# An attention block and a six-node cell: the prologue rebuilt, the cell's weights made node by node, an eighth paired step

## Chip, cores and metric

One NeuronCore of a Trainium2 chip runs the kernel. The metric is the device time of one execution, in microseconds.

## What is computed

The block is a pre-norm transformer layer on x of 4 sequences x 1024 tokens x 128, in f32. Attention has 16 heads of 8; the cell has 6 nodes, each with 8 heads of 16 and two chained projections for queries, keys and values.

```python
x = x + attention(layernorm(x))          # 16 heads, dk = 8, with biases
n[-1] = layernorm(x)
for c in range(6):                       # nsrc = min(c + 1, 5)
    q = ew[c,0] * (n[c-1] @ We[eq] + be[eq])
    k = ew[c,1] * (n[c-nsrc] @ We[ek] + be[ek])
    v = ew[c,2] * (n[c-nsrc+nsrc//2] @ We[ev] + be[ev])
    o = softmax((q @ Wq[c])(k @ Wk[c])^T / 4) (v @ Wv[c]) @ Wo[c]   # 8 heads of 16
    n[c] = act_w[c] * o + q
x = x + layernorm(n[5]) * g + b
```

## The kernel before

The work is 32 steps of 8 heads over 1024x1024 scores: 8 steps of attention (two halves of the heads for each sequence) and 24 of the cell (6 nodes, 4 sequences). Each step needs a first pass that takes the row maxima of its scores (TensorE into `ring`, VectorE reduces) and a second that takes scores minus maxima (TensorE into `sc`), exponentials (ScalarE into `probs`) and the product with the values (TensorE into `acc`). The maxima run 24 slots of 32 ahead: iteration g computes the scores of step g, the maxima of steps g and g+1, and the projections of step g+2, with loads issued by SyncE in a fixed order. Queries and keys are split into three bf16 parts, stored, and loaded again as stacked rows; in a paired step two heads share TensorE's rows, at 0 and at 64, with whole tiles of 128 columns, and otherwise a score is made of four column tiles of 32. Before iteration -1, the first with maxima, the prologue (iteration -2 and a list of jobs on `ring`) normalises and turns all four sequences and makes the weight sets of attention and of all six nodes.

Of the kernel before, what the change touches and what calls it, by code (L numbers as in the profile page):

```python
# [29 lines left out]
D = 128  # L30
# [12 lines left out]
PAIRED = 2 * B - 1  # L43
# [11 lines left out]
AT_END_T, AT_END_B, AT_END_O = (20, 20, 27), 29, 31  # L55
LEAD = 24
# [50 lines left out]

def carries(g):

    return 0 <= g - 1 < STEPS  # L110
# [28 lines left out]
def projections(g, n):  # L139

    at = [("k", AT_K)] * has_proj(g) + [("q1", AT_Q1)] * has_q1(g) + [("q", AT_Q)] * has_proj(g) + [("v", AT_V)] * has_max(g)
    apart = int(paired(g) and paired(g + 1))
    return [(kind, half) for kind, slot in at for half in range(2) if n == slot + half * apart]


def sc_uses(g):

    uses = []
    for n in range(SLOTS):
        scores = [("s", 4 * n + j) for j in range(GROUP)] if has_b(g) else []  # L150
        uses += maximum_rows(g, n) + scores[:2] + projections(g, n) + scores[2:]
    return uses
# [23 lines left out]
def per_iteration(g):  # L176
# [13 lines left out]
        "loads": 16 * (3 * (has_proj(g) and g > G0) + 2 * has_max(g) + 2 * carries(g)),  # L190
# [54 lines left out]
def preln_attention_cell(nc, x, Wq, bq, Wk, bk, Wv, bv, Wo, bo, ew, act_w, We, be, fWq, fWk, fWv, fWo, ln_g, ln_b, out):  # L245
    EDGES = edges()
    N_EDGES = We.shape[0]
# [18 lines left out]
    rdens = dram("rdens", [2 * GROUP, S])  # L266
    mrows = dram("mrows", [2, 3, GROUP, S], BF16)
    negs = dram("negs", [3, 2, S], BF16)

    with ExitStack() as ctx:  # L270
# [6 lines left out]
        def sem(name):  # L277
# [40 lines left out]
        shift = sb("shift", [128, D])  # L318
        end_rden = sb("end_rden", [128, 4, 4, GROUP, 1])
# [10 lines left out]

        raw = probs[:, :, :, :].rearrange("p a b c -> p (a b c)")[:, 0:(4 + N_EDGES + 4 * NODES) * D].rearrange(
            "p (m d) -> p m d", d=D)

        def we_raw(c, w):
            return raw[:, 4 + EDGES[c][w], :]

        def w_raw(c, w):
            return raw[:, 4 + N_EDGES + NODES * w + c, :]
        prep = v_sb[:, :, :, :, :].rearrange("p a b c d -> p (a b c d)")
        half_q = q_aug[:, 1, :, :].rearrange("p a b -> p (a b)").bitcast(F32)  # L340
        half_k = k_aug[:, 1, :, :].rearrange("p a b -> p (a b)").bitcast(F32)
        st_a = half_q[:, 0:SETS * A_COLS].rearrange("p (s c) -> p s c", s=SETS)
        st_o = half_q[:, SETS * A_COLS:SETS * A_COLS + 2 * O_COLS].rearrange("p (s c) -> p s c", s=2)
        st_v = half_k[:, 0:SETS * D].rearrange("p (s c) -> p s c", s=SETS)

        st_z = half_k[:, SETS * D:SETS * D + NODES * 2].rearrange("p (s c) -> p s c", s=NODES)
        x_in = [ctx_t[:, b // 2, b % 2, :].rearrange("p (k d) -> p k d", k=NB) for b in range(B)]
        x_out = [rden_b[:, 0, :], rden_b[:, 1, :], node_t[:, :], rest_t[:, :]]

        at_we, at_wo, at_woc, at_small, at_brow, at_be = 0, 1536, 1664, 2176, 2304, 3072  # L350
        we_t = prep[:, at_we:at_we + 2 * NODES * D].rearrange("p (c w d) -> p c w d", w=2, d=D)
        wo_t = prep[:, at_wo:at_wo + D]
        wo_c = prep[:, at_woc:at_woc + 2 * D].rearrange("p (t a e) -> p t a e", t=2, e=DH)
        small = prep[:, at_small:at_small + 64]
        ew_b, aw_b = small[:, 0:3 * NODES], small[:, 18:18 + NODES]
        bes = small[:, 24:24 + 2 * NODES]
        bvo = small[:, 42:44]
        ones2 = small[:, 44:46]
        ones_col, one = ones2[:, 0:1], ones2[0:1, 0:1]
        brow = prep[0:1, at_brow:at_brow + 4 * D].rearrange("p (w h c) -> p w h c", w=2, h=2)  # L360
        be_rows = prep[0:20, at_be:at_be + D]
# [5 lines left out]
        def end_bank(what, n):  # L367
# [4 lines left out]
        names = """prep_in1 prep_in2 prep_x_stored prep_ln prep_jobs prep_evac prep_stored prep_zero prep_cleared  # L372
            prep_id prep_x prep_x_rest prep_norm prep_step ones_set consts
# [5 lines left out]
            end_gain end_done end_stored tok_stored tok_step var_ready sd_done rstd_done xhat_done xt_stored final_step final_stored""".split()  # L379
# [84 lines left out]
        def input_loaded(eng, b):  # L464

            if b:
                eng.wait_ge(s["prep_x_rest"], 16 * (B - 1))
            else:
                eng.wait_ge(s["prep_x"], 16)

        def flat(region):
            return region.rearrange("p a b -> p (a b)")

        JOBS = [("wt", w) for w in range(3)] + [("bcol", 0), ("x_t", 0), ("xhat_t", 0)]
        FIRST_JOBS = len(JOBS)
        JOBS += [("x_t", 1), ("xhat_t", 1), ("wo_t", 0), ("be", 0)]
        JOBS += [(kind, c) for c in range(NODES) for kind in ("wek_t", "wev_t")] + [("bo", 0)]
        JOBS += [("cols", c) for c in range(NODES)] + [("wo_c", t) for t in range(2)]  # L480
        JOBS += [(kind, c) for c in range(NODES) for kind in ("wkk", "wvv")]
        JOBS += [(kind, b) for b in (2, 3) for kind in ("x_t", "xhat_t")]
        job_at = {j: n for n, j in enumerate(JOBS)}

        def job_banks(n):

            return {2 * (n % 2), 2 * (n % 2) + 1} if JOBS[n][0] in ("x_t", "xhat_t") else {n % 4}

        def job_place(n):
            bank = min(job_banks(n))  # L490
            return ring[:, bank // 2], ring[:, bank // 2, bank % 2, 0:D]

        def job_after(n):

            kind, i = JOBS[n]
            reads = {"bo": ("wo_t", 0), "wkk": ("wek_t", i), "wvv": ("wev_t", i), "cols": ("be", 0)}
            if kind == "wo_c" and i == 1:
                reads["wo_c"] = ("bo", 0)
            before = [m for m in range(n) if job_banks(m) & job_banks(n)]
            if kind in reads:  # L500
                before.append(job_at[reads[kind]])
            return max(before, default=-1) + 1

        N_IN1 = 3 + 4
        N_IN2 = 1 + 7 + 5
        N_STORED1 = 6
        N_STORED = 5


        @block.sync  # L510
        def _(sp):

            def load(dst, src, part):
                sp.dma_start(dst, src).then_inc(s[f"prep_in{part}"], 16)  # L514

            def x_store(b, what):

                sp.wait_ge(s["prep_evac"], job_at[what, b] + 1)
                dst, m = (resid[2 * b], 2 * b) if what == "x_t" else (xt[b], 2 * b + 1)
                sp.dma_start(dst, x_out[m % 4]).then_inc(s["prep_x_stored"], 16)  # L520

            for b in range(B):
                sp.dma_start(x_in[b], x[b].rearrange("(k p) d -> p k d", p=128)).then_inc(s["prep_x_rest" if b else "prep_x"], 16)
                if b == 0:
                    for n, w in enumerate((Wq, Wk, Wv)):
                        load(raw[:, n, :], w, 1)
                    sp.wait_ge(s["prep_zero"], 1)
                    for w, bias in enumerate((bq, bk)):
                        for h in range(2):
                            load(brow[:, w, h, :].rearrange("p (a e) -> p a e", e=DH)[:, :, 0:8],  # L530
                                 bias[64 * h:64 * h + 64].rearrange("(o a e) -> o a e", o=1, e=8), 1)
            x_store(0, "x_t")
            x_store(0, "xhat_t")
            for h in range(2):
                sp.dma_start(set_a[h], st_a[:, h, :]).then_inc(s["prep_x_stored"], 16)
                sp.dma_start(set_v[h], st_v[:, h, :]).then_inc(s["prep_x_stored"], 16)
            sp.wait_ge(s["prep_x_stored"], 16 * N_STORED1)

            def second_part():

                x_store(1, "x_t")
                x_store(1, "xhat_t")
                sp.wait_ge(s["prep_step"], 3)
                sp.wait_ge(s["prep_evac"], job_at["wvv", NODES - 1] + 1)
                sp.dma_start(set_a[2:].rearrange("s p c -> p s c"), st_a[:, 2:, :]).then_inc(s["prep_stored"], 16)
                sp.dma_start(set_v[2:].rearrange("s p c -> p s c"), st_v[:, 2:, :]).then_inc(s["prep_stored"], 16)
                sp.dma_start(set_o[0:2].rearrange("s p c -> p s c"), st_o).then_inc(s["prep_stored"], 16)
                sp.dma_start(set_o[2:, :, 0:D].rearrange("c p d -> p c d"),
                             raw[:, 4 + N_EDGES + 3 * NODES:4 + N_EDGES + 4 * NODES, :]).then_inc(s["prep_stored"], 16)
                sp.dma_start(set_o[2:, :, D:].rearrange("c p w -> p c w"), st_z).then_inc(s["prep_stored"], 16)  # L550
                sp.wait_ge(s["prep_x_stored"], 16 * (N_STORED1 + 2))
# [113 lines left out]
            def body(g, pair):  # L665
# [57 lines left out]
                if g == G0:  # L723
                    loads_after(g, pair)
# [706 lines left out]
```

## Time and profile before

| | |
|---|---|
| Time, median of 3 runs | 3167.01 us (3163.59 to 3168.01) |
| Profiled execution | 3161.86 us, span 3160.1 us |
| PE busy | 3025.7 us (96%) |
| DVE busy | 2571.8 us (81%), of it 2048 maxima of 1220 ns |
| ACT busy | 2378.9 us (75%), of it 4096 exponentials of 602 ns |
| POOL busy | 803.0 us (25%) |
| First maxima | 97 us from the start of the span |

PE is the TensorE matmul, DVE is VectorE, ACT is ScalarE, POOL is GpSimd, SP is SyncE, which issues the transfers. Busy shares are averages over stages. In the chain of waits a line says when a piece of the path begins, how long it is, and whose it is. Times within the trace are counted from the start of the span.

### The profile page before, as it was taken

Reading aid. Unit: us, or ns where it says so; the run is one execution under the profiler, and the core shown is the slowest. Engines: PE = TensorE matmul, PEld = TensorE weight load, DVE = VectorE, ACT = ScalarE, POOL = GpSimd, SP = SyncE. Lnnn points to the kernel's source line nnn. Section 1 sums busy time; section 2 is a strip of 40 time slices with the busy share of each in tenths; the row PEclk is TensorE's granted clock in tenths of the full one; section 3 lists DMA queues with packets and bytes.
Section 4 is the critical chain, followed back from the end, with each engine's and each line's share of the span. In section 5 each row is a group of like instructions: output and inputs, shape, how many; then the busy total and the mean of one; then the engine's idle time right before and its main releaser. Section 6 shows DMA issues by size and latency. Waiting matters only on the chain.

```text
span 3160.1 us, 86642 instructions
## 1 busy us (share of the span) xinstructions
PE 3025.7 (96%) x37369; PEld 1241.8 (39%) x37369; DVE 2571.8 (81%) x2488; ACT 2378.9 (75%) x4611; POOL 803.0 (25%) x688
## 2 busy tenths in 40 slices
PE   4799999999999999999999999999999999999997
PEld 3122222223444444444444444444444444444432
DVE  7789888888887888888888888888878888878882
ACT  0088888887777777777777777877777877777776
POOL 1212232313223122222112222112222112222212
PEclk7599999999999999999999999999999999999999
DMA  5412332354443553443453453554453544444401
GB/s 158 126 54 66 87 91 72 87 114 94 98 84 95 105 106 88 91 99 95 98 107 85 89 102 89 104 107 88 92 97 91 102 107 91 101 84 101 73 24 36
DMA packets 165466, 290.50 MB, mean 92 GB/s; under 512 B 36319, under 2 KB 66675, under 8 KB 164934
## 3 DMA queue, kind: packets, MB, share of 16 engines
q1 hardware_dynamic: 165084, 284.97, 40.7%
q8 instruction: 293, 4.80, 0.7%
q14 instruction: 89, 0.73, 0.1%
HBM read 192.62 MB, written 92.24 MB: 90 GB/s over the span
## 4 chain that ended last, share of the span: by engine, by line
PE 86%; ACT 4%; DVE 4%; issue 2%; SPq 2%; DMA 1%; POOL 1%; ACTq 0%; POOLq 0%; DVEq 0%
PE acc L912 27%; PE sc L880 26%; PE ring L892 22%; PE sc L851 5%; ACT probs L1046 4%; DVE mx L1403 3%; PE sc L848 2%; PE ring L861 2%; POOL xhat L1156 0%; DMA xt<-rest_t 0%; ACT ctx_t L1087 0%; PE ring L871 0%; SPq L514 0%; PE sc L833 0%; DMA res_sb<-resid 0%
## 5 line engine op out<-in xcount | busy, mean ns | idle before, releaser
L1403 DVE TENSOR_REDUCE mx<-ring 128x1 f32<-128x1024 f32 x2048 | 2428.5, 1220 | 482.0 <-PE ring L892 472.3
L1046 ACT ACTIVATE probs<-sc 128x512 f32<-128x512 f32 x4096 | 2150.5, 602 | 546.3 <-PE sc L880 541.7
L892 PE MATMUL ring<-k_aug,q_aug 96*32 96x512 bf16 (+1 forms) x13696 | 1587.5, 382 | 27.8 <-DVE mx L1403 18.4
L880 PE MATMUL sc<-q_aug,k_aug 99*32 99x512 bf16 (+1 forms) x13696 | 1555.0, 381 | 36.4 <-ACT probs L1046 22.2
L912 PE MATMUL acc<-probs,v_sb 128*32 128x512 f32 x8192 | 1079.6, 595 | 5.0 <-ACT ctx_t L1087 3.5
L880 PEld LDWEIGHTS sc<-q_aug,k_aug 99*32 99x32 bf16 (+1 forms) x13696 | 435.2, 95 | 895.9 <-ACT probs L1046 508.8
L892 PEld LDWEIGHTS ring<-k_aug,q_aug 96*32 96x32 bf16 (+1 forms) x13696 | 435.6, 96 | 555.7 <-DVE mx L1403 280.5
L455 POOL CAST msp<-mx 128x32 bf16<-128x32 f32 x64 | 13.5, 211 | 1300.5 <-DVE mx L1403 1300.5
L912 PEld LDWEIGHTS acc<-probs,v_sb 128*32 128x32 f32 x8192 | 246.6, 110 | 220.4 <-issue 75.3
L455 POOL CAST ksp<-k 128x1024 bf16<-128x1024 f32 x31 | 32.2, 1038 | 817.3 <-ACT k L1064 789.0
L1128 POOL TENSOR_TENSOR ctx_t<-ctx_t,rden_b 128x2048 f32<-128x2048 f32 x31 | 141.3, 4558 | 48.3 <-DMA rden_b<-rdens 48.3
L1064 ACT ACTIVATE q<-sc,w_a 128x512 f32<-128x512 f32 x110 | 75.6, 687 | 36.4 <-PE sc L851 34.6
L1087 ACT ACTIVATE ctx_t<-acc 128x512 f32<-128x512 f32 x128 | 75.9, 593 | 1.6 <-PE acc L912 1.6
L1130 POOL TENSOR_TENSOR ctx_t<-ctx_t 128x1024 f32<-128x1024 f32 x31 | 73.2, 2362 | 2.4
L851 PE MATMUL sc<-xk,w_a 128*128 128x512 f32 x124 | 65.8, 647 | 7.4 <-DVE rest_t L1304 6.2
L1345 DVE SCALAR_TENSOR_TENSOR node_t<-ring,w_o,res_sb 128x1024 f32<-128x1024 f32 x31 | 39.8, 1285 | 39.0 <-PE ring L861 39.0
L851 PE MATMUL sc<-xq,w_a 128*128 128x512 f32 x124 | 65.1, 639 | 5.9 <-ACT k L1064 5.9
L457 POOL TENSOR_TENSOR rest<-q,qsp 128x1024 f32<-128x1024 f32 x32 | 69.3, 2166 | 2.6
L462 POOL TENSOR_TENSOR qsp<-rest,qsp 128x1024 bf16<-128x1024 f32 x32 | 68.8, 2150 | 2.6
L848 PE MATMUL sc<-w_v,xv 128*128 128x128 f32 x512 | 69.0, 287 | 0.0
L848 PEld LDWEIGHTS sc<-w_v,xv 128*128 128x128 f32 x512 | 61.6, 196 | 16.6 <-issue 14.1
L457 POOL TENSOR_TENSOR rest<-k,ksp 128x1024 f32<-128x1024 f32 x31 | 66.3, 2140 | 2.5
(133 smaller groups left out, 921.8 us busy)
## 6 DMA issues: line engine op xcount, KB each, us to landing
k_aug<-parts_k SPq DMA_DIRECT2D x300, 128.0 KB
q_aug<-parts_q SPq DMA_DIRECT2D x300, 128.0 KB
parts_k<-ksp SPq DMA_DIRECT2D x32, 768.0 KB, 4.5
parts_q<-qsp SPq DMA_DIRECT2D x32, 768.0 KB, 3.6
xv<-xt SPq DMA_DIRECT2D x32, 512.0 KB, 5.4
res_sb<-resid SPq DMA_DIRECT2D x32, 512.0 KB, 6.7
xk<-xt SPq DMA_DIRECT2D x31, 512.0 KB, 3.6
xq<-xt SPq DMA_DIRECT2D x31, 512.0 KB, 4.4
```

The source lines that it names most:

```text
L457: eng.tensor_tensor(tmp, src, parts[0], ALU.subtract).then_inc(step, 1)
L848: last = pe.matmul(bank[:, 128 * k:128 * k + 128], xv[:, at:at + 128], w_v[:, :], start=True, stop=True)
L851: last = pe.matmul(bank, w[:, D * col:D * col + D], src[:, 512 * half:512 * half + 512], start=True, stop=True)
L880: last = pe.matmul(bank[m, :], k_aug[rows, g % 2, h, 128 * kc + m.start:128 * kc + m.stop], q_aug[rows, g % 2, h, 512 * qh:512 * qh + 512] ...
L892: last = pe.matmul(region[m, half, :], q_aug[rows, par, h, 128 * qb + m.start:128 * qb + m.stop], k_aug[rows, par, h, 512 * half:512 * hal ...
L912: last = pe.matmul(acc[32 * j:32 * j + 32, :], v_sb[:, par, kc, GROUP * hg + j, :], probs[:, t_in % PRING, j, :], start=kc == 0, stop=kc == 7)
L1046: act.activation(probs[:, n % PRING, score_head(g, n, j), :], bank, ACT.Exp).then_inc(s["exp_done"], 1)
L1064: last = act.activation(tile[:, 512 * half:512 * half + 512], bank, ACT.Identity, bias=w[:, 3 * D + col:3 * D + col + 1])
L1087: act.activation(ctx_t[:, par, q // 2, 512 * (q % 2):512 * (q % 2) + 512], acc[:, :], ACT.Copy).then_inc(s["acc_free"], 1)
L1128: pool.tensor_tensor(part, part, rden_b[:, :, :], ALU.mult).then_inc(s["ctx_step"], 1)
L1130: pool.tensor_tensor(part[:, 0, :], part[:, 0, :], part[:, 1, :], ALU.add).then_inc(s["ctx_step"], 1)
L1403: dve.tensor_reduce(mx[:, at // 16, at % 16 // 2, h:h + 1], region, AX.XY, ALU.max).then_inc(free, 1)
```

## The change

The prologue makes only what step 0 needs: Wq, Wk and Wv are turned into `acc`, sequence 0 is normalised and turned, its k and q are projected and split, and the parts go to a dense layout of 64 rows. K's parts are stored and loaded by SyncE's queue, q's by ScalarE's. Iteration -1 begins its maxima with that; its projections move to slots 9 to 13, and Wo and sequences 1 to 3 are turned in slots 14 to 28 through the banks of `sc`. The node weights are made in iterations 0 to 5, one node in each: ten loads at the head of the iteration, two transposes at slot 19, four products at slot 23, GpSimd's scalings between, four stores. The projections of attention use 64 columns, and step 7, the last of attention, is paired too.

```diff
...
-PAIRED = 2 * B - 1
+PAIRED = 2 * B
...
+AT_START_K, AT_START_Q, AT_START_V, AT_START_WO, AT_START_X = 9, 11, 13, 14, 17
+AT_TURN, AT_JOIN = 19, 23
...
+def prepares(g):
+    return 0 <= g < NODES
...
+def attention_proj(g):
+    return has_proj(g) and g + 2 < ATTN_STEPS
...
 def projections(g, n):
+    if g == G0 + 1:
+        return [(kind, half) for kind, slot in (("k", AT_START_K), ("q", AT_START_Q), ("v", AT_START_V)) for half in range(2) if n == slot]
     at = [("k", AT_K)] * has_proj(g) + [("q1", AT_Q1)] * has_q1(g) + [("q", AT_Q)] * has_proj(g) + [("v", AT_V)] * has_max(g)
...
+def preparations(g, n):
+    if g == G0 + 1:
+        in_x = [(kind, b, half) for b in range(1, B) for kind in ("x_t", "xhat_t") for half in range(2)]
+        return [("wo", n - AT_START_WO)] * (0 <= n - AT_START_WO < 3) + in_x[n - AT_START_X:][:1] * (n >= AT_START_X)
+    if prepares(g):
+        return [("turn", 0)] * (n == AT_TURN) + [("join", 0)] * (n == AT_JOIN)
+    return []
...
+        def aug_sources(par, hg):
+            return [(e, [parts[par].rearrange("a (j e g d) t -> g e a d j t", g=2, e=2, d=DKA)[hg, e] for parts in (parts_ka, parts_qa)])
+                    for e in range(2)]
+        PART_LOADS = [[(0, 0), (0, 1), (0, 2), (1, 3), (1, 4), (2, 5)], [(0, 0), (0, 3), (0, 5), (1, 1), (1, 4), (2, 2)]]
+        def start_loads(eng, which, hg):
+            heads = slice(GROUP * hg, GROUP * hg + 2)
+            aug = (k_aug, q_aug)[which]
+            for part, t in PART_LOADS[which]:
+                if hg == 0:
+                    eng.wait_ge(s[f"{'kq'[which]}0_stored{part}"], 16)
+                for e, sources in aug_sources(0, hg):
+                    at = slice(64 * e + DKA * t, 64 * e + DKA * t + DKA)
+                    eng.dma_start(aug[at, 0, heads, :], sources[which][part]).then_inc(aug_loaded[hg], 16)
...
+            def x_store(b, what):
+                dst, src = (resid[2 * b], x_turned[b]) if what == "x_t" else (xt[b], xhat_turned[b])
+                sp.dma_start(dst, src).then_inc(s[f"x_stored{b}"], 16)
+            def start():
+                sp.wait_ge(s["w_placed"], 3)
+                sp.wait_ge(s["bias_scaled"], 1)
+                sp.dma_start(set_a[0:2].rearrange("s p c -> p s c"), st_a).then_inc(s["set_stored"], 16)
+                sp.dma_start(set_v[0:2].rearrange("s p c -> p s c"), st_v).then_inc(s["set_stored"], 16)
+                sp.wait_ge(s["x0_placed"], 1)
+                x_store(0, "x_t")
+                sp.wait_ge(s["xhat0_low"], 1)
+                sp.wait_ge(s["xhat0_high"], 1)
+                x_store(0, "xhat_t")
+                for ready, a in ((1, 0), (3, 1), (0, 2)):
+                    sp.wait_ge(s["k_step"] if ready else s["k_split"], max(ready, 1))
+                    sp.dma_start(parts_ka[0, a], ksp[0:64, a, :]).then_inc(s[f"k0_stored{a}"], 16)
+                start_loads(sp, 0, 0)
+                start_loads(sp, 0, 1)
+                sp.dma_start(ew_b[:, :], ew.rearrange("(o c) w -> o (c w)", o=1).partition_broadcast(128)).then_inc(s["small_in"], 16)
+                sp.dma_start(aw_b[:, :], act_w.rearrange("(o c) -> o c", o=1).partition_broadcast(128)).then_inc(s["small_in"], 16)
+                sp.dma_start(gain[:, :], ln_g.rearrange("(o c) -> o c", o=1).partition_broadcast(128)).then_inc(s["small_in"], 16)
+                sp.dma_start(shift[:, :], ln_b.rearrange("(o c) -> o c", o=1).partition_broadcast(128)).then_inc(s["small_in"], 16)
+                sp.wait_ge(s["set_stored"], 32)
+                sp.wait_ge(s["x_stored0"], 32)
+                loads_for(G0 + 1, None)
+                sp.wait_ge(s["consts"], 1)
+                sp.dma_start(negs, k_aug[KR:KM, 0, 2:4, :]).then_inc(s["negs_stored"], 16)
+                sp.wait_ge(s["negs_stored"], 16)
+                negs_loads(0)
+                negs_loads(1)
+            def node_loads(c):
+                for m, w in ((0, We[EDGES[c][0]]), (1, fWq[c]), (4, We[EDGES[c][1]]), (5, We[EDGES[c][2]]), (6, fWk[c]), (7, fWv[c])):
+                    sp.dma_start(node_w[:, m, :], w).then_inc(s["node_in"], 16)
+                for w in range(3):
+                    sp.dma_start(node_be[:, w:w + 1], column(be[EDGES[c][w]])).then_inc(s["node_in"], 16)
+                sp.dma_start(set_o[2 + c, :, 0:D], fWo[c]).then_inc(s["node_out"], 16)
+            def node_stores(c, g, pair):
+                sc_emptied(sp, g, pair, ("join", 0))
+                sp.wait_ge(s["node_ready"], c + 1)
+                sp.dma_start(set_a[2 + c, :, 0:3 * D], q1[:, 0:3 * D]).then_inc(s["node_out"], 16)
+                sp.dma_start(set_a[2 + c, :, 3 * D:], node_cols[:, 0:3]).then_inc(s["node_out"], 16)
+                sp.dma_start(set_v[2 + c], node_w[:, 3, :]).then_inc(s["node_out"], 16)
+                sp.dma_start(set_o[2 + c, :, D:], node_cols[:, 3:5]).then_inc(s["node_out"], 16)
...
+                if prepares(g):
+                    wait(sp, s["node_out"], 80 * g)
+                    node_loads(g)
...
-                if g == G0:
-                    aug_loads(g, 1)
-                    sp.wait_ge(s["consts"], 1)
-                    sp.dma_start(negs, k_aug[KR:KM, 0, 2:4, :]).then_inc(s["negs_stored"], 16)
-                    sp.wait_ge(s["negs_stored"], 16)
-                    negs_loads(0)
-                if g == G0:
-                    loads_after(g, pair)
-                if g == G0:
-                    second_part()
-                    negs_loads(1)
+                if g == G0 + 1:
+                    sc_emptied(sp, g, pair, ("wo", 2))
+                    sp.wait_ge(s["st_o_set"], 1)
+                    sp.dma_start(set_o[0:2].rearrange("s p c -> p s c"), st_o).then_inc(s["o_stored"], 16)
+                    for b in (1, 2):
+                        for what in ("x_t", "xhat_t"):
+                            sc_emptied(sp, g, pair, (what, b, 1))
+                            x_store(b, what)
...
+                if g == G0 + 1:
+                    for what in ("x_t", "xhat_t"):
+                        sc_emptied(sp, g, pair, (what, 3, 1))
+                        x_store(3, what)
+                    for b in range(1, B):
+                        sp.wait_ge(s[f"x_stored{b}"], 32)
+                    sp.wait_ge(s["o_stored"], 16)
+                if prepares(g):
+                    node_stores(g, g, pair)
...
+            def preparation(g, pair, use):
+                kind, i = use[0], use[1]
+                bank = sc_claim(pe, g, pair, use)
+                if kind in ("x_t", "xhat_t"):
+                    if kind == "x_t":
...
+                    src = (x_in if kind == "x_t" else x_norm)[i]
+                    for k in range(4):
+                        last = pe.transpose(bank[:, 128 * k:128 * k + 128], src[:, 4 * use[2] + k, :], ident[:, :])
...
+                elif kind == "turn":
+                    pe.wait_ge(s["node_in"], 144 * (g + 1))
+                    for w in range(2):
+                        last = pe.transpose(bank[:, D * w:D * w + D], node_w[:, 4 + w, :], ident[:, :])
+                else:
+                    sc_emptied(pe, g, pair, ("turn", 0))
+                    pe.wait_ge(s["node_ready"], g + 1)
+                    for w in range(2):
+                        pe.matmul(bank[:, D * w:D * w + D], node_turned[:, w], node_w[:, 6 + w, :], start=True, stop=True)
+                        last = pe.matmul(bank[:, 2 * D + w:2 * D + w + 1], node_w[:, 6 + w, :], node_be_kv[:, w:w + 1], start=True, stop=True)
+                last.then_inc(s["scores_ready"], 1)
...
-                    col, src = {"k": (2, src_k), "q1": (0, src_q), "q": (1, q1 if has_q1(g) else src_q)}[kind]
-                    last = pe.matmul(bank, w[:, D * col:D * col + D], src[:, 512 * half:512 * half + 512], start=True, stop=True)
+                    col, src = {"k": (2, src_k), "q1": (0, xq), "q": (1, q1 if has_q1(g) else src_k)}[kind]
+                    rows = HEADS * DKA if attention_proj(g) else D
+                    last = pe.matmul(bank[0:rows, :], w[:, D * col:D * col + rows], src[:, 512 * half:512 * half + 512], start=True, stop=True)
...
-            pe.wait_ge(s["prep_id"], 3)
-            pe.wait_ge(s["prep_in1"], 16 * N_IN1)
-            pe.wait_ge(s["prep_step"], 1)
-            jobs(0, FIRST_JOBS)
-            pe.wait_ge(s["prep_evac"], FIRST_JOBS)
+            turned_weights()
+            pe.wait_ge(s["x_in0"], 16)
+            turned_tokens(0, x_in[0], "x0_turned")
+            pe.wait_ge(s["start_norm"], 1)
+            turned_tokens(1, x_norm[0], "xhat0_turned")
+            pe.wait_ge(s["w_placed"], 3)
+            pe.wait_ge(s["xhat0_low"], 1)
+            pe.wait_ge(s["xhat0_high"], 1)
             body(G0, None)
-            jobs(FIRST_JOBS, job_at["wo_t", 0])
-            pe.wait_ge(s["prep_in2"], 16 * N_IN2)
-            jobs(job_at["wo_t", 0], len(JOBS))
-            pe.wait_ge(s["prep_evac"], len(JOBS))
+            pe.wait_ge(s["x0_placed"], 1)
             body(G0 + 1, None)
...
+            def start_parts():
+                for ready, a in ((1, 0), (3, 1), (0, 2)):
+                    act.wait_ge(s["q_step"] if ready else s["q_split"], max(ready, 1))
+                    act.wait_ge(s["h_step"] if ready else s["h_split"], max(ready, 1))
+                    act.dma_start(parts_qa[0, a], qsp[0:64, a, :]).then_inc(s[f"q0_stored{a}"], 16)
+                start_loads(act, 1, 0)
+                start_loads(act, 1, 1)
...
+                elif kind == "turn":
+                    for w in range(2):
+                        last = act.activation(node_turned[:, w], bank[:, D * w:D * w + D], ACT.Copy, scale=ew_b[:, 3 * g + 1 + w:3 * g + 2 + w])
+                else:
+                    act.activation(q1[:, 2 * D:4 * D], bank[:, 0:2 * D], ACT.Copy)
+                    last = act.activation(node_cols[:, 2:5:2], bank[:, 2 * D:2 * D + 2], ACT.Copy)
+                last.then_inc(s["exp_done"], 1)
...
+                if g == 0:
+                    act.wait_ge(s["o_stored"], 16)
+                    for b in range(1, B):
+                        act.wait_ge(s[f"x_stored{b}"], 32)
...
-            deviation(0)
+            start()
             body(G0, None)
-            for b in range(1, B):
-                deviation(b)
-            act.wait_ge(s["prep_evac"], len(JOBS))
-            act.wait_ge(s["prep_stored"], 16 * N_STORED)
-            act.wait_ge(s["prep_x_stored"], 16 * (N_STORED1 + 6))
+            start_parts()
+            act.wait_ge(s["small_in"], 64)
...
+            def node(g, pair):
+                pool.wait_ge(s["node_in"], 144 * (g + 1))
+                pool.tensor_tensor(node_cols[:, 0:1], node_be[:, 0:1], ew_b[:, 3 * g:3 * g + 1], ALU.mult)
+                pool.tensor_tensor(node_be_kv, node_be[:, 1:3], ew_b[:, 3 * g + 1:3 * g + 3], ALU.mult)
+                pool.memset(node_cols[:, 1:2], 0.0)
+                pool.tensor_copy(node_cols[:, 3:4], aw_b[:, g:g + 1])
+                pool.tensor_tensor(node_w[:, 0, :], node_w[:, 0, :], ew_b[:, 3 * g:3 * g + 1].broadcast_to([128, D]), ALU.mult)
+                pool.tensor_scalar(node_w[:, 1, :], node_w[:, 1, :], DH ** -0.5, None, ALU.mult).then_inc(s["node_ready"], 1)
...
-            body(G0, None)
+            start_deviation(0)
+            pool.wait_ge(s["start_rstd"], 1)
+            sc_emptied(pool, G0, None, ("q", 0))
+            low = slice(0, S // 2)
+            split(pool, s["pool_tick"], q32[0:64, low], [qsp[0:64, a, low] for a in range(3)], rest[0:64, low], s["q_step"], 0, s["q_split"])
             pool.wait_ge(s["q_split"], 1)
-            pool.wait_ge(s["prep_evac"], len(JOBS))
-            pool.wait_ge(s["prep_stored"], 16 * N_STORED)
+            for b in range(1, B):
+                start_deviation(b)
+                start_normalise(b)
+            start_operands()
...
+            start_mean(0)
+            dve.wait_ge(s["start_rstd"], 1)
+            for k in range(NB):
+                last = dve.tensor_scalar(x_norm[0][:, k, :], x_in[0][:, k, :], in_mv[:, 0, k, 0:1], in_rstd[:, 0, k:k + 1], ALU.subtract, ALU.mult)
+            last.then_inc(s["start_norm"], 1)
+            dve.wait_ge(s["xhat0_turned"], 1)
+            dve.tensor_copy(xhat_turned[0][:, 0:512], ring[:, 1, 0, :]).then_inc(s["xhat0_low"], 1)
+            start_mean(1)
+            sc_emptied(dve, G0, None, ("k", 1))
+            split(dve, s["dve_tick"], k32[0:64, :], [ksp[0:64, a, :] for a in range(3)], tmp_k[0:64, :], s["k_step"], 0, s["k_split"])
+            sc_emptied(dve, G0, None, ("q", 1))
+            high = slice(S // 2, S)
+            split(dve, s["dve_tick"], q32[0:64, high], [qsp[0:64, a, high] for a in range(3)], tmp_q[0:64, :], s["h_step"], 0, s["h_split"])
+            start_mean(2)
+            start_mean(3)
+            dve.wait_ge(s["small_in"], 64)
...
```

## Rows read from the trace of the kernel before

**Rows 1.** The chain of waits from 19 to 100 us: start us, us, what.

```profile
39.09 7.20 DMA parts_q<-qsp
...
63.09 6.07 DMA negs<-k_aug
...
86.56 7.75 DMA xt<-rest_t
...
97.29 1.02 PE ring L892 x4
```

**Rows 2.** Windows of the maxima's line: us, DVE busy (x), PEclk, DMA, GB/s.

```profile
97.00:163.00 66.00, 60.83 (x52) 0.53 0.27 77
...
463.00:563.00 100.00, 85.54 (x74) 1.00 0.32 84
...
1463.00:2463.00 1000.00, 799.02 (x674) 1.00 0.46 96
```

**Rows 3.** The page's costliest groups, TensorE's products of 128x128: busy, mean | idle.

```profile
L848 PE MATMUL sc<-w_v,xv 128*128 128x128 f32 x512 | 69.0, 287 | 0.0
```

More of the change, by code:

```diff
@@ L189, in per_iteration @@
         "last": 1 * (t == "last"),
-        "loads": 16 * (3 * (has_proj(g) and g > G0) + 2 * has_max(g) + 2 * carries(g)),
+        "loads": 16 * ((2 + has_q1(g)) * (has_proj(g) and g > G0) + 2 * has_max(g) + 2 * carries(g)),
     }
@@ L341, in preln_attention_cell @@
[L341 to L347, printed above, removed]
@@ L356, in preln_attention_cell @@
[L356 to L361, printed above, removed]
+        stage = probs[:, :, :, :].rearrange("p a b c -> p (a b c)")
+        at_raw, at_a, at_v, at_o, at_wo_t, at_wo_c, at_small, at_out = 0, 512, 1286, 1542, 1802, 1930, 2186, 3072
+        raw = stage[:, at_raw:at_raw + 4 * D].rearrange("p (m d) -> p m d", d=D)
@@ new lines, in preln_attention_cell @@
+        free = [stage[:, at_out + S * n:at_out + S * n + S] for n in range(5)] + [node_t[:, :], rest_t[:, :], res_sb[:, :]]
+        x_turned, xhat_turned = free[0::2], free[1::2]
+        half_q = q_aug[:, 1, :, :].rearrange("p a b -> p (a b)").bitcast(F32)
+        tmp_k, tmp_q = half_q[:, 0:S], half_q[:, S:S + S // 2]
+        node_w = q1[:, :].rearrange("p (m d) -> p m d", d=D)
+        node_turned = xq[:, 0:2 * D].rearrange("p (w d) -> p w d", d=D)
+        node_cols = xq[:, 2 * D:2 * D + 5]
@@ L479, in preln_attention_cell @@
[L479 to L502, printed above, removed]
@@ L510, in _, with column @@
         @block.sync
         def _(sp):
[L513 to L520, printed above, removed]
+            def column(row):
+                return row.rearrange("(d o) -> d o", o=1)
@@ L528, in _ @@
                     for w, bias in enumerate((bq, bk)):
                         for h in range(2):
[L530 to L536, printed above, removed]
@@ new lines, in turned_weights, with turned_tokens @@
+            def turned_weights():
+                pe.wait_ge(s["prep_id"], 3)
+                pe.wait_ge(s["w_in"], 48)
+                for w in range(3):
+                    last = pe.transpose(acc[:, D * w:D * w + D], raw[:, w, :], ident[:, :])
+                last.then_inc(s["w_turned"], 1)
+            def turned_tokens(r, src, done):
+                for k in range(NB):
+                    last = pe.transpose(ring[:, r, k // 4, 128 * (k % 4):128 * (k % 4) + 128], src[:, k, :], ident[:, :])
+                last.then_inc(s[done], 1)
@@ L1050, in body @@
                             projected(g, pair, use)
+                        for use in preparations(g, n):
+                            prepared(g, pair, use)
                     for use in chores(g, n):
@@ L1063, in projected @@
                     w = w_a if g > G0 else st_a[:, 0, :]
-                    last = act.activation(tile[:, 512 * half:512 * half + 512], bank, ACT.Identity,
-                                          bias=w[:, 3 * D + col:3 * D + col + 1])
+                    rows = HEADS * DKA if attention_proj(g) else D
+                    last = act.activation(tile[0:rows, 512 * half:512 * half + 512], bank[0:rows, :], ACT.Identity,
+                                          bias=w[0:rows, 3 * D + col:3 * D + col + 1])
                 last.then_inc(s["exp_done"], 1)
@@ new lines, in start_operands @@
+            def start_operands():
+                pool.wait_ge(s["wo_in"], 48)
+                for h in range(2):
+                    pool.tensor_copy(st_o[:, h, D + 1:], ident[:, 8:9])
+                    last = pool.tensor_copy(wo_c[:, h, :, 0:8], raw[:, 3, 64 * h:64 * h + 64].rearrange("p (a e) -> p a e", e=8))
+                last.then_inc(s["st_o_set"], 1)
+            def node(g, pair):
[6 more added lines that the diff above has]
+                pool.tensor_scalar(node_w[:, 1, :], node_w[:, 1, :], DH ** -0.5, None, ALU.mult).then_inc(s["node_ready"], 1)
@@ L1170, in body @@
                                 pool.wait_ge(s["ctx_done"], value("out", g, pair, 1))
-                        split(pool, s["pool_tick"], src[:, :], [parts[:, a, :] for a in range(3)], rest[:, :], s[step],
+                        split(pool, s["pool_tick"], src[rows, :], [parts[rows, a, :] for a in range(3)], rest[rows, :], s[step],
                               value("proj", g, pair, 0, 3), s[done])
                         if use == "k":
+                            if attention_proj(g):
+                                pool.wait_ge(s["k_split"], value("proj", g, pair, 1))
                             between(g, pair)
+                    if attention_proj(g):
+                        pool.wait_ge(s["q_split"], value("proj", g, pair, 1))
                 else:
                     between(g, pair)
+                if prepares(g):
+                    node(g, pair)
                 if has_max(g):
@@ new lines, in start_mean @@
+            def start_mean(b):
+                dve.wait_ge(s[f"x_in{b}"], 16)
+                for k in range(NB):
+                    last = dve.bn_stats(in_stats[:, b, k, :], x_in[b][:, k, :])
+                last.then_inc(s["start_stats"], 1)
+                dve.wait_ge(s["start_stats"], b + 1)
+                for k in range(NB):
+                    last = dve.bn_aggr(in_mv[:, b, k, :], in_stats[:, b, k, :])
+                last.then_inc(s["start_mean"], 1)
+                dve.wait_ge(s["start_mean"], b + 1)
+                dve.tensor_scalar(in_var[:, b], in_mv[:, b, :, 1], 1e-5, None, ALU.add).then_inc(s["start_var"], 1)
@@ new lines, in _ @@
+            start_mean(0)
+            dve.wait_ge(s["start_rstd"], 1)
+            for k in range(NB):
+                last = dve.tensor_scalar(x_norm[0][:, k, :], x_in[0][:, k, :], in_mv[:, 0, k, 0:1], in_rstd[:, 0, k:k + 1], ALU.subtract, ALU.mult)
+            last.then_inc(s["start_norm"], 1)
+            dve.wait_ge(s["xhat0_turned"], 1)
+            dve.tensor_copy(xhat_turned[0][:, 0:512], ring[:, 1, 0, :]).then_inc(s["xhat0_low"], 1)
+            start_mean(1)
+            sc_emptied(dve, G0, None, ("k", 1))
```

346 lines of the change are left out of this document (126 added, 220 removed).

## The prediction

> In the steady state TensorE, VectorE's maxima and ScalarE's exponentials run side by side; where the change acts, the start, neither does. The first maximum comes at 97 us, and the stretch before it is a string of transfers: the q parts land at 46 us, then come the loads of both head groups, the -1 rows, the stores of all weight sets, and last the stores of the turned tokens, at 94 us [rows 1]. The first maxima need only step 0's parts of one head group. The change stores those parts before anything else, issues k and q on two queues, and lets the rest follow behind. I estimate the first maximum at 40 us: x normalised and projected by about 22 us, parts split and stored by about 32, twelve loads and their landing after that. That takes 57 us off the path that sets the end.
>
> Some is given back. The iteration of first maxima runs at 1.17 us a maximum with TensorE at about half clock [rows 2]; it now also holds the turning of three sequences, Wo and later projections. With 48 transposes near 0.29 us [rows 3] and waits for ScalarE, busy issuing loads, I put 13 us.
>
> The eighth paired step: a paired step takes 64 maxima at 74 per 100 us, 86.5 us; an unpaired one at 67.4, 95.0 us [rows 2]. That takes off 8.5 us.
>
> The node work adds two transposes and four small products to each of six iterations, about 1.4 us of TensorE each by the 128x128 rows [rows 3], with four ScalarE copies, and more transfers at the head of the queue that also carries the denominators. I put 8 us for all.
>
> Sum: 3167 - 57 + 13 - 8.5 + 8 = 3122; since the pieces of the node work partly fit into idle time, 3119.
>
> The strongest way to the other side: the node transfers, first in the sync queue, make denominators and row loads late, and VectorE, which runs in order, stalls some 10 us or more in each of the six iterations while the start gains only 40; then about 3180 us.
>
> I predict 3119 us, range 3099 to 3142; faster 0.94, same 0.03, slower 0.03.

## The result and the profile after

The changed kernel takes 3115.53 us (median of 4 runs, 3111.12 to 3117.26), the kernel before 3165.3 us beside it (4 runs, 3162.17 to 3168.01): ratio 0.9843, 95% interval 0.9831 to 0.9855, that is 46 to 53 us or 1.6% less. The profiled executions lie 45 us apart, spans 3160.1 and 3115.3 us, and the readings below are of these two.

Two landmarks divide the span: the first maximum, and the reciprocal of the denominators, which VectorE takes once an iteration, in slot 6 of iterations 1 to 31. The view is of one line's instructions: count, least, median and greatest duration in ns, first and last start in us. Of the kernel before:

```profile
L1403 DVE TENSOR_REDUCE mx<-ring x2048: 1160/1224/1228, 98.3 to 3081.4; 128x1 f32<-128x1024 f32 x187
L1356 DVE RECIPROCAL rden<-den x31: 541/544/544, 261.9 to 3078.8; 128x64 f32<-128x64 f32 x31
```

The same two lines of the changed kernel:

```profile
L1471 DVE TENSOR_REDUCE mx<-ring x2048: 1159/1224/1227, 40.9 to 3036.2; 128x1 f32<-128x1024 f32 x187
L1424 DVE RECIPROCAL rden<-den x31: 541/543/544, 217.1 to 3033.6; 128x64 f32<-128x64 f32 x31
```

| us | before | after | difference |
|---|---|---|---|
| first maximum | 98.3 | 40.9 | -57.4 |
| first maximum to first reciprocal | 163.6 | 176.2 | +12.6 |
| first to last reciprocal | 2816.9 | 2816.5 | -0.4 |

The start is 57.4 us shorter, 12.6 of it is given back in iterations -1 and 0, and the 30 steps between the reciprocals take as long as before, though an eighth step is paired.

The chain of waits after, where [rows 1] had the parts, the -1 rows and the stores of all sequences (start us, us, what):

```profile
22.10 2.06 DVE ksp L486
...
37.45 7.24 DMA w_v<-set_v
44.73 3.67 PE sc L884 x4
48.40 1.02 PE ring L925 x4
```

The path no longer waits for a store to land; of stores it holds only the issue of k's last part (0.45 us). The piece left out is SyncE issuing one transfer after another, from 24.7 to 37.4 us: 24 loads of k's parts, four small loads, and the loads for iteration -1, of which `w_v` is the last. The path enters the maxima only at 48.4 us, because the first ones, from 37 us on, stop again. TensorE's timeline (start us, us, engine line operation, and in brackets the idle time before it and its releaser):

```profile
37.17 1.04 PE L925 MATMUL ring<-k_aug,q_aug 48*128 48x512 bf16 x4 [16.63 <-DMA q_aug<-parts_qa]
42.22 1.03 PE L925 MATMUL ring<-k_aug,q_aug 48*128 48x512 bf16 x2 [4.01 <-DVE mx L1471]
44.73 1.97 PE L884 MATMUL sc<-xk,w_a 128*64 128x512 f32 x2 [1.48 <-DMA w_v<-set_v]
```

VectorE's first maxima, by its own timeline:

```profile
40.93 3.58 DVE L1471 TENSOR_REDUCE mx<-ring 128x1 f32<-128x1024 f32 x3 [8.16 <-DMA shift<-in_L_ffn_ln_b]
```

TensorE has the first scores ready at 38.2 us, but VectorE waits until 40.9 for the last of the four small loads (`shift`, for the last layernorm), which no maximum needs. That wait is not on the path: the three maxima end at 44.5 us, and TensorE goes on at 44.7, when the weights have landed.

The maxima's pace after, beside [rows 2] (DVE busy, count, PEclk, DMA, GB/s):

```profile
40.00:106.00 66.00, 49.15 (x42) 0.55 0.31 90
300.00:400.00 100.00, 84.53 (x73) 1.00 0.34 76
1463.00:2463.00 1000.00, 802.10 (x677) 1.00 0.47 97
```

In 66 us of iteration -1 there are 42 maxima where [rows 2] had 52; later the pace is the same. The products of [rows 3] are unchanged:

```profile
L880 PE MATMUL sc<-w_v,xv 128*128 128x128 f32 x512 | 69.1, 287 | 0.0
```

### The profile page after: what moved, and what is told of

The parts are those of the page before. It is cut to its first block, busy times and chain, and to the rows that moved or that the text cites. A ratio compares the mean times of both kernels' runs of the same rounds, so it can differ in the third digit from the quotient of the medians.

```text
span 3115.3 us, 85265 instructions
## 1 busy us (share of the span) xinstructions
PE 3001.5 (96%) x36592; PEld 1228.1 (39%) x36592; DVE 2534.8 (81%) x2359; ACT 2391.4 (77%) x4651; POOL 834.2 (27%) x760
## 4 chain that ended last, share of the span: by engine, by line
PE 87%; ACT 5%; DVE 4%; issue 2%; DMA 1%; POOL 1%; SPq 0%; ACTq 0%; POOLq 0%; DVEq 0%
PE acc L945 27%; PE sc L913 27%; PE ring L925 22%; PE sc L884 5%; ACT probs L1135 4%; DVE mx L1471 3%; PE sc L880 2%; PE ring L894 2%; ACT ctx_t L1179 0%; POOL xhat L1277 0%; PE ring L904 0%; DMA res_sb<-resid 0%; PE sc L835 0%; SPq L507 0%; PE sc L865 0%
## 5 line engine op out<-in xcount | busy, mean ns | idle before, releaser
L925 PE MATMUL ring<-k_aug,q_aug 96*32 96x512 bf16 (+1 forms) x13312 | 1576.1, 382 | 44.8 <-DVE mx L1471 20.2
L913 PE MATMUL sc<-q_aug,k_aug 99*32 99x512 bf16 (+1 forms) x13312 | 1553.1, 381 | 37.1 <-ACT probs L1135 25.4
L479 POOL CAST msp<-mx 128x32 bf16<-128x32 f32 x64 | 13.4, 210 | 1280.2 <-DVE mx L1471 1280.2
L479 POOL CAST ksp<-k 128x1024 bf16<-128x1024 f32 (+1 forms) x31 | 32.1, 1035 | 823.9 <-ACT k L1156 823.2
L1156 ACT ACTIVATE q<-sc,w_a 128x512 f32<-128x512 f32 (+1 forms) x110 | 75.5, 687 | 39.7 <-PE sc L884 38.0
L884 PE MATMUL sc<-xk,w_a 128*128 128x512 f32 (+1 forms) x152 | 83.3, 660 | 5.0 <-DMA res_sb<-resid 3.6
L1156 ACT ACTIVATE k<-sc,w_a 128x512 f32<-128x512 f32 (+1 forms) x62 | 42.5, 686 | 39.2 <-PE sc L884 36.9
L481 POOL TENSOR_TENSOR rest<-q,qsp 128x1024 f32<-128x1024 f32 (+2 forms) x32 | 67.8, 2117 | 2.6
L486 POOL TENSOR_TENSOR qsp<-rest,qsp 128x1024 bf16<-128x1024 f32 (+2 forms) x32 | 67.4, 2106 | 2.6
L481 POOL TENSOR_TENSOR rest<-k,ksp 128x1024 f32<-128x1024 f32 (+1 forms) x31 | 66.3, 2139 | 2.5
```

The costliest lines, as they stand in the source:

```text
L481: eng.tensor_tensor(tmp, src, parts[0], ALU.subtract).then_inc(step, 1)
L884: last = pe.matmul(bank[0:rows, :], w[:, D * col:D * col + rows], src[:, 512 * half:512 * half + 512], start=True, stop=True)
L913: last = pe.matmul(bank[m, :], k_aug[rows, g % 2, h, 128 * kc + m.start:128 * kc + m.stop], q_aug[rows, g % 2, h, 512 * qh:512 * qh + 512] ...
L925: last = pe.matmul(region[m, half, :], q_aug[rows, par, h, 128 * qb + m.start:128 * qb + m.stop], k_aug[rows, par, h, 512 * half:512 * hal ...
L1156: last = act.activation(tile[0:rows, 512 * half:512 * half + 512], bank[0:rows, :], ACT.Identity, bias=w[0:rows, 3 * D + col:3 * D + col + 1])
```

## Experiments: what held the first maximum

**The node weights out of the kernel before.**

```diff
-        JOBS += [(kind, c) for c in range(NODES) for kind in ("wek_t", "wev_t")] + [("bo", 0)]
-        JOBS += [("cols", c) for c in range(NODES)] + [("wo_c", t) for t in range(2)]
-        JOBS += [(kind, c) for c in range(NODES) for kind in ("wkk", "wvv")]
+        JOBS += [("x_t", 1), ("xhat_t", 1), ("wo_t", 0), ("bo", 0)]
+        JOBS += [("wo_c", t) for t in range(2)]
...
-            for n, w in enumerate((fWq, fWk, fWv, fWo)):
+            for n, w in ((3, fWo),):
...
```

> The kernel before without its node weights: the loads of We, Wq, Wk, Wv of the cell and of be, their scalings, transposes and products are left out; the sets' stores stay, with zeros and the raw output weights, so the cell computes with other weights. If the order of the queue and the stores held the first maxima, only the issue of the large weight loads (29.6 to 37.7 us in the trace) leaves the path: first maximum near 90 us, time 8 us shorter than before, about 3157 us. If the making of the node weights held them (TensorE works on it from 43 to 62 us), the first maximum comes 18 us or more earlier, and the time is 3147 us or less.

3148.62 us, ratio 0.9958 (0.9944 to 0.9973). The time alone would speak for the node work; the landmarks do not:

```profile
L1395 DVE TENSOR_REDUCE mx<-ring x2048: 1159/1224/1227, 94.0 to 3068.3; 128x1 f32<-128x1024 f32 x187
L1348 DVE RECIPROCAL rden<-den x31: 541/544/544, 256.3 to 3065.6; 128x64 f32<-128x64 f32 x31
```

The first maximum comes 4.3 us earlier, the first reciprocal 5.6; the other 7.6 us lie between the reciprocals, in steps whose only difference is the cell's weights. VectorE's timeline shows what took over: the copy of sequence 3 waits 19.5 us for a tile whose store is late in the queue, where it waited 5.89 us before. The kernel before:

```profile
81.44 1.22 DVE L1302 COPY node_t<-ring 128x1024 f32<-128x1024 f32 x1 [5.89 <-DMA xt<-rest_t]
```

and without the node weights:

```profile
76.92 1.22 DVE L1294 COPY node_t<-ring 128x1024 f32<-128x1024 f32 x1 [19.50 <-DMA xt<-rest_t]
```

**The stores' waits out of the kernel before, nothing left out.**

```diff
+    if g == G0 + 1:
+        return [(kind, half) for kind, slot in (("k", 9), ("q", 11), ("v", 13)) for half in range(2) if n == slot]
...
-        x_out = [rden_b[:, 0, :], rden_b[:, 1, :], node_t[:, :], rest_t[:, :]]
+        x_out = [rden_b[:, 0, :], rden_b[:, 1, :], node_t[:, :], rest_t[:, :], q1[:, :],
+                 xtok[:, :, :].rearrange("p k d -> p (k d)"), ctx_t[:, 0, 0, :], res_sb[:, :]]
...
+                if g == 0:
+                    act.wait_ge(s["prep_stored"], 16 * N_STORED)
+                    act.wait_ge(s["prep_x_stored"], 16 * (N_STORED1 + 6))
...
-            act.wait_ge(s["prep_stored"], 16 * N_STORED)
-            act.wait_ge(s["prep_x_stored"], 16 * (N_STORED1 + 6))
...
```

> The kernel before, with nothing left out, but with its waits for stores taken off the way to the first maximum: the turned sequences get eight tiles in place of four, so that none waits for a store; ScalarE waits for the stores at the start of iteration 0 and not of iteration -1; and the projections of iteration -1 stand at slots 9 to 13, as in the changed kernel. If the stores at the end of one queue held the first maximum, it comes when the turning ends, near 77 us in place of 98, and the time is some 20 us shorter than before. If TensorE's and VectorE's list of jobs held it, the first maximum stays above 90 us and the time within 8 us of before.

3150.13 us, ratio 0.9969 (0.9955 to 0.9982), 12 us less than before, where some 20 were expected:

```profile
L1405 DVE TENSOR_REDUCE mx<-ring x2048: 1161/1224/1227, 80.3 to 3070.5; 128x1 f32<-128x1024 f32 x187
L1358 DVE RECIPROCAL rden<-den x31: 541/543/545, 251.0 to 3067.8; 128x64 f32<-128x64 f32 x31
```

The first maximum comes 18.0 us earlier, as the waits for stores would have it, but 10.9 us of that reach the reciprocal: the projections, which stood ahead of the maxima, now stand among them. The first maximum follows the last turned tile:

```profile
79.21 1.04 PE L895 MATMUL ring<-k_aug,q_aug 48*128 48x512 bf16 x4 [1.32 <-DVE res_sb L1306]
```

**Both together.** The edits of the two runs above in one kernel.

> The same without the node weights, as in the run that left them out of the kernel before alone (there the first maximum came 4.3 us earlier). If stores and node work held the first maximum side by side, so that taking one away uncovers the other, it now comes near 62 us, 32 us earlier than without the nodes alone, and the first reciprocal near 228 us; what is left to the changed kernel's 41 us is the start itself, two queues for the loads and parts stored first. If the node work hardly counted, it comes near 77 us as with the stores' waits alone taken away. The time is read from the first reciprocal, since other weights shorten the cell's steps.

3133.07 us, ratio 0.9912 (0.9897 to 0.9927):

```profile
L1397 DVE TENSOR_REDUCE mx<-ring x2048: 1160/1224/1227, 61.8 to 3053.5; 128x1 f32<-128x1024 f32 x187
L1350 DVE RECIPROCAL rden<-den x31: 541/543/553, 241.0 to 3050.8; 128x64 f32<-128x64 f32 x31
```

61.8 us for the first maximum, as expected. The first reciprocal was expected at 228 and came at 241: the loads for iteration -1 still stand behind 48 loads of parts and the -1 rows, and TensorE waits for them with three maxima done:

```profile
74.22 3.78 PE L850 MATMUL sc<-xk,w_a 128*128 128x512 f32 x4 [10.09 <-DMA w_v<-set_v]
```

VectorE's maxima stop for 13.39 us there:

```profile
78.79 4.62 DVE L1397 TENSOR_REDUCE mx<-ring 128x1 f32<-128x1024 f32 x4 [13.39 <-PE ring L891]
```

**Sequences turned first, in the changed kernel.**

```diff
-        return [("wo", n - AT_START_WO)] * (0 <= n - AT_START_WO < 3) + in_x[n - AT_START_X:][:1] * (n >= AT_START_X)
+        return [("wo", n)] * (n < 3) + in_x[3 * (n - 3):3 * (n - 2)] * (3 <= n < 7)
```

> The changed kernel with the turning of Wo and of sequences 1 to 3 moved from slots 14 to 28 of iteration -1 to its slots 0 to 6, ahead of the first maximum; nothing else moves. If the gain lies in having little ahead of the first maximum, and the sequences are only a part of that little, the first maximum comes when GpSimd has normalised sequence 3 (50 us in the changed kernel's trace) and it is turned, near 54 us in place of 41; iteration -1 then has no turning left and is some 8 us shorter, so the time rises by about 4 us, to 3120 us. If instead the wait for the other sequences is what held the first maxima at 98 us before, most of the gain goes: 3140 us or more.

3123.53 us, ratio 0.9877 (0.9861 to 0.9894):

```profile
L1471 DVE TENSOR_REDUCE mx<-ring x2048: 1161/1224/1227, 60.3 to 3044.6; 128x1 f32<-128x1024 f32 x187
L1424 DVE RECIPROCAL rden<-den x31: 541/543/544, 227.8 to 3041.9; 128x64 f32<-128x64 f32 x31
```

The first maximum comes 19.4 us later, more than expected (the turning took TensorE and ScalarE 7.7 us after GpSimd's end); 8.7 us return in the lighter iteration -1, and the rest, 10.7 us, stays at the first reciprocal (the medians of the time lie 8.0 us apart). The larger share expected of the sequences, 3140 us or more, is ruled out. After its first three maxima this kernel waits only 0.83 us, where the run before it stopped for 13.39:

```profile
64.62 4.71 DVE L1471 TENSOR_REDUCE mx<-ring 128x1 f32<-128x1024 f32 x4 [0.83 <-PE ring L925]
```

## Experiments: the steps of attention

The starts of the reciprocals give each interval; an iteration with a turned output (2, 4, 6, 8) is longer. From iteration 1 to 6, five intervals take 439.1 us before (261.9 to 701.0) and 441.4 after (217.1 to 658.5); from 6 to 8, 196.2 before (701.0 to 897.2) and 189.9 after (658.5 to 848.4); from 8 to 9, 99.7 before and 103.3 after. How far such intervals repeat is seen in two kernels that are alike up to there but for one step's projections, the changed one and the one with seven paired steps below: their first reciprocals are 0.3 us apart, their five intervals 0.2.

In the interval from 8 to 9 TensorE waits for loads, and the products after the wait are slower; before, and then after the change:

```profile
981.15 1.98 PE L851 MATMUL sc<-xk,w_a 128*128 128x512 f32 x4 [1.23 <-DMA res_sb<-resid]
```

```profile
934.47 3.46 PE L884 MATMUL sc<-xk,w_a 128*128 128x512 f32 x4 [3.57 <-DMA res_sb<-resid]
```

**The node work out of the changed kernel.**

```diff
 def prepares(g):
-    return 0 <= g < NODES
+    return False
...
+                if g == 0:
+                    for c in (2, 4, 6):
+                        for sets in (set_a, set_v, set_o):
+                            sp.dma_start(sets[c:c + 2], sets[0:2]).then_inc(s["node_out"], 16)
...
```

> The changed kernel without the node weights' work in iterations 0 to 5; the sets of the nodes are copies of attention's two sets, moved by nine transfers in iteration 0, so the cell computes with other weights. By the steps of the two traces (0.2 less to 0.8 us more in each of five iterations) the node work is worth about 3 us in all, and the time is 3112 us. By the prediction's 8 us it is 3107 us. By the rival that the node transfers make denominators late it is lower still.

3102.02 us, ratio 0.9811 (0.9796 to 0.9825). The reciprocals of iterations 1 to 6:

```profile
L1428 DVE RECIPROCAL rden<-den x6: 541/544/545, 215.3 to 653.8; 128x64 f32<-128x64 f32 x6
```

Five intervals take 438.5 us, 2.9 less than with the node work, and the first reciprocal comes 1.8 us earlier: 4.7 us in all. In these five intervals TensorE is busy 414.57 us with the node work and 409.28 without it. The rest of the 14.7 us between the spans lies from iteration 6 on, where no node work is, and where this kernel's cell has other weights. Of that rest 3.2 us lie in the one interval from 8 to 9, which is short again, with TensorE's wait at 1.8 us:

```profile
843.60:943.70 100.10, 97.60 (x1345) 40.44 (x1344) 79.52 (x83) 76.28 (x147) 31.47 (x29) 1.00 0.44 96
```

In the kernels of before, leaving the node weights out shortened this interval by 0.9 to 1.1 us. So whether the 3.2 us belong to the node work or to the other weights is not shown, and the node work is worth 4.7 us, or up to 7.9.

**Seven paired steps.**

```diff
-PAIRED = 2 * B
+PAIRED = 2 * B - 1
...
-    return has_proj(g) and g + 2 < ATTN_STEPS
+    return has_proj(g) and g + 2 < PAIRED
```

> The changed kernel with seven paired steps again: step 7, the last of attention, is projected to 128 columns, stored and loaded in the cell's layout, and computed with four column tiles; the dense weights then put other rows into its heads. By the traces, where the two steps around the mixed iteration gain 6.3 us and the step after them loses 3.6, the time rises by 3 to 6 us, to 3118 to 3122 us, with 100 us from the reciprocal of iteration 6 to that of 7, and 96 to the next. By the prediction's 8.5 us it is 3124 us.

3119.74 us, ratio 0.9868 (0.9853 to 0.9882). Windows from reciprocal to reciprocal, from iteration 6 to 7, 7 to 8 and 8 to 9, with seven paired steps (length, then PE, PEld, DVE, ACT, POOL busy with counts, PEclk, DMA, GB/s):

```profile
659.00:759.50 100.50, 99.58 (x1021) 32.22 (x1020) 79.64 (x83) 76.18 (x147) 31.46 (x29) 1.00 0.44 96
759.50:854.90 95.40, 94.10 (x1329) 41.67 (x1328) 77.55 (x67) 74.14 (x145) 23.37 (x19) 1.00 0.46 96
854.90:957.60 102.70, 99.16 (x1345) 40.62 (x1344) 79.52 (x84) 76.49 (x147) 31.49 (x29) 0.98 0.41 94
```

and with eight, the changed kernel:

```profile
658.50:749.70 91.20, 84.70 (x577) 22.91 (x574) 79.18 (x84) 75.88 (x147) 31.47 (x29) 1.00 0.51 112
749.70:848.40 98.70, 98.39 (x1005) 30.84 (x1004) 77.56 (x68) 74.24 (x145) 23.31 (x19) 1.00 0.44 92
848.40:951.70 103.30, 98.95 (x1345) 40.99 (x1344) 79.46 (x84) 76.31 (x147) 31.50 (x29) 0.98 0.41 93
```

The first two lines sum to 195.9 and 189.9 us: the eighth pair is worth 6.0 us. It gains 9.3 us in the first interval, where its scores and maxima now meet another paired step's, and loses 3.3 in the second, where paired scores now meet unpaired maxima. The third line, a long one in both, does not come from the pairing.

In the interval from 7 to 8 of the changed kernel, paired scores (51*128) stand between unpaired maxima (96*32) and products with the values (128*32):

```profile
788.29 1.03 PE L945 MATMUL acc<-probs,v_sb 128*32 128x512 f32 x8
789.25 0.39 PE L913 MATMUL sc<-q_aug,k_aug 51*128 51x512 bf16 x2
789.57 0.61 PE L925 MATMUL ring<-k_aug,q_aug 96*32 96x512 bf16 x8
790.12 0.66 PE L913 MATMUL sc<-q_aug,k_aug 51*128 51x512 bf16 x2
790.71 0.62 PE L925 MATMUL ring<-k_aug,q_aug 96*32 96x512 bf16 x8
791.15 1.03 PE L945 MATMUL acc<-probs,v_sb 128*32 128x512 f32 x8
```

The starts of two such products in an unpaired iteration of the cell:

```profile
991.35 1.05 PE L945 MATMUL acc<-probs,v_sb 128*32 128x512 f32 x8
993.96 1.05 PE L945 MATMUL acc<-probs,v_sb 128*32 128x512 f32 x8
```

## Why the prediction was right

**The forecast of 3119 us against the measured 3115.5 held, and its two large terms held in size.** It put the first maximum at 40 us in place of 97, and the trace shows 40.9 in place of 98.3. It put 13 us for what the heavier iterations after it give back. The second landmark is the reciprocal of the denominators, which VectorE takes once an iteration: from the first maximum to the first reciprocal the way grew by 12.6 us, from 163.6 to 176.2. The small terms behind that did not all hold, and part of the agreement is luck, as said below.

**The main cause** is the start: the first maximum comes 57.4 us earlier and the first reciprocal 44.8 us earlier, and from there to the last reciprocal nothing changes in sum (2816.9 us before, 2816.5 after). No single wait held the first maximum before. By its place in the chain of waits it was the string of stores at the end of one queue; with those waits taken away alone (and the projections moved among the maxima, as in the changed kernel), the first maximum came 18.0 us earlier and the first reciprocal 10.9. With the making of the cell's weights (the node weights) left out alone, it was 4.3 and 5.6 us, since a copy then waited 19.5 us for a tile to be stored, where it waited 5.9 before. With both, 36.5 and 20.9 us. So the two ran side by side, each hiding part of the other. Turning (transposing) the other three sequences ahead of the first maximum again, in the changed kernel, cost 10.7 us at the first reciprocal.

The four shares of 44.8 us at the first reciprocal, each kernel against the one before it and in this order: 10.9 us for the waits on stores (261.9 to 251.0), 10.0 for making the node weights first (to 241.0), 13.2 for the rest of the start (to 227.8), 10.7 for turning the other sequences first (to 217.1). The 13.2 us is a difference between two kernels that differ in much (the bf16 parts of k and q stored first, a denser layout, k and q on two queues, the loads of iteration -1, the one with the first maxima, ahead of the rows that hold -1, the first node's weights made in iteration 0). Hardly any of it lies at the first maximum (61.8 against 60.3 us). The traces place it just behind: without the rest of the start TensorE waits 10.1 us for iteration -1's weights, issued behind 48 loads of parts, and VectorE's maxima stop for 13.4 us; with it they stop for 0.8. Which of the differences brings that was not tried.

**How the 40 us came about was in part other than forecast.** The forecast counted the parts split and stored by 32 us, and then twelve loads and their landing. The last q part that the first scores need had landed at 37.2 us, and the scores were ready at 38.2. The last 2.7 us were a wait that the forecast did not have: VectorE stood for four small loads, queued behind the loads of k's parts, that no maximum needs. It delayed the landmark and not what follows, since TensorE stopped for weights after three maxima anyway; what those loads put on the path is their issue, 1.9 us ahead of the weights' own.

**The reason given for the give-back was half right.** The turning among the maxima costs: without it iterations -1 and 0 took 167.5 us in place of 176.2, so it makes up 8.7 of the 12.6 us. But TensorE did not wait for ScalarE busy with issuing loads, as the prediction had it. ScalarE's issues end at 37.1 us; TensorE's projection waited until 44.7 us for the iteration's own weights, which SyncE issued behind 24 loads of parts and four small ones. The pace that the forecast started from was also misread: 1.17 us is VectorE's busy time per maximum in that stretch before (60.83 us for 52), while they came every 1.27 us (52 in 66 us), and every 1.57 after the change (42 in 66 us).

**The eighth paired step (two heads sharing TensorE's rows) was put at 8.5 us and measured 6.0**, as the sum of two iterations with eight pairs against seven (189.9 and 195.9 us). The step that failed was to take the difference of two average paces, 86.5 and 95.0 us, as the worth of one step. Between paired and unpaired steps stands one iteration that has paired scores and unpaired maxima, and it is no mean of the two: 98.7 us here against 95.4 for a wholly unpaired one in that place. Pairing another step moves this iteration on and does not remove it. In it TensorE is busy 98.39 of 98.7 us, and a slot, from one product with the values to the next, takes 2.86 us against 2.61 in an unpaired iteration (starts 788.29 and 791.15 us, 991.35 and 993.96), though it has 4 products for scores where the unpaired slot has 16. The Trainium skill, TensorEngine Tiling (Array Packing), Tiling Modes, Key Properties, says that changing the tiling mode, and not just the tile, drains TensorE. The mixed slot changes four times between row tiles (scores) and column tiles (maxima, values), and its 0.25 us more are in line with that; no run separates the draining from other costs of the change.

**The node work was put at 8 us, less 3 for what fits into idle time, and measured 4.7**: 2.9 us over five steps and 1.8 us at the first reciprocal, against the changed kernel without it. TensorE's busy time grew by 5.3 us in the five steps, 1.1 a step where 1.4 was forecast, and the steps by 2.9, so 2.4 us of it went into idle time (in the first of these steps, 86.7 us, TensorE is busy 81.6). The size holds with one reservation: the kernel without the node work is 3.2 us shorter in a later interval as well, which is the next point.

**What was not forecast:** the interval at the end of attention, from the eighth reciprocal to the ninth, grew from 99.7 to 103.3 us, with seven paired steps too (102.7). TensorE waits 3.57 us there for the loads that follow the last store of attention, where it waited 1.23 before, and the four products after the wait take 3.46 us in place of 1.98. That took back more than half of the pairing's gain. Why the loads land later was not settled. The kernel before with the waits for stores alone taken away waits 2.4 us there (interval 100.9), so about 1 us of it varies between kernels with the same work; the changed kernel without node work and with other weights waits 1.8 us (100.1), so one of these two seems to have a part in it; which was not shown.

**Where luck came in:** behind the first reciprocal the forecast gives -3.5 us (-8.5 for the pair, +8 and -3 for the node work), and the traces -0.4, which is -6.3 + 2.3 + 3.6 from the first reciprocal to the ninth: a smaller gain and a loss that nobody had priced nearly cancel. In all the forecast was 48 us less; the two profiled executions lie 45 us apart and the medians 50, and the changed kernel's executions alone spread over 6 us. That the forecast lies within 3.5 us of the median is closer than its small terms deserve.

**The strongest way to the other side** was that node transfers at the head of the queue make VectorE wait for denominators by 10 us or more a step. It did not happen: the five steps grew by 2.3 us in all against the kernel before, and no wait shows before the reciprocals.

## What to carry to other kernels

When several transfers and jobs stand ahead of the first useful work, ask what that work needs and clear everything else at once: of two holds that ran side by side, taking away one brought 5.6 or 10.9 us, both together 20.9, and the whole start rebuilt 44.8. Then look at the second thing that the work needs: the first maximum moved by only 1.5 us with the rest of the start, but nearly 12 us were gained right behind it, where the next loads had been late. Put work that is needed later among steps whose busiest engine still has idle time, and count what the steps grow by, not what the work lasts. Before pairing one more step of a chain, look at the seam between the two forms: it moves and does not go.

## What the runs showed of the hardware

TensorE's clock: in the changed kernel's iteration 8 to 9 the granted clock was 0.98 and not 1.00, and the same in two other kernels with a wait of 2.8 and 3.1 us there (102.7 us each). The four f32 products of 128x512 after the standing wait of 3.57 us took up to 1222 ns each, at a granted clock of 0.57 over their 3.6 us, against 592 ns otherwise: the 1.2 GHz level against the 2.4. With 1.23 us of waiting before the change they took 592 to 697 ns. So that wait cost its length and 1.5 us more.

GpSimd: normalising one sequence (eight pieces of 128x128, one operation with two scalars) took GpSimd 6.22 us and VectorE 2.15 us in the same kernel. Three of them on GpSimd end at 50.2 us; with the turning behind them, 7.7 us, that is why turning the sequences first put the first maximum at 60.3.

Issuing transfers: in the changed kernel's start, 24 loads of 32 KB took SyncE 9.43 us to issue and another 24 took ScalarE 8.82 us in an overlapping stretch, 0.37 to 0.39 us each. The path from 24.7 to 37.4 us is such issuing.

The cell's steps were shorter with other weights: 2809.3 us between the first and the last reciprocal in the kernel before without node weights, against 2816.9, with the same instructions there. The cause was not sought; it means that a run that leaves data out is to be read by its landmarks and not by its time alone.
